# A second gathered tile made from single columns in the second layer too, with a transposed table built in the transition

## The edit

In the second layer, from round 2 on, the last tile of the block in slot 0 is left out of the gather and made from columns as in the first layer; TensorE transposes the columns beside the edge features of the block in slot 2, which in this layer run four blocks ahead. The table of columns for it is a transposed `x1`, which takes the place of the first layer's sums in `aggA`. The transition builds it: TensorE transposes the normalized rows of each chunk four chunks later (`turn_x1`), and ScalarE copies them into `aggA` (`keep_x1`). GpSimd now normalizes all four parts of a chunk, where it did three and ScalarE one. The permutation of nodes within a chunk moves from ScalarE's batch norm to the reading by TensorE. In the second layer the dense step reads `aggA`, so TensorE's `chunk_turn` and ScalarE's `input1` go.

```diff
-    COL_FROM = 5
+    COL_FROM = (5, 2)
+    COL_SLOT = (0, 2)
+    COL_LEAD = (-COL_FROM[0], ROUNDS - COL_FROM[0] - COL_FROM[1])
...
-    POOL_KN = 3
...
-        xT = aggB
+        xT = (aggB, aggA)
...
+        def column_round(layer, r):
+            return r + COL_LEAD[layer]
+        def columns_free(layer, r):
+            return r * RING + (layer * BLOCKS + COL_SLOT[layer] + 1)
...
# GpSimd
-                for k in range(POOL_KN):
+                for k in range(KN):
...
-            gather(1, x1, 0, ROUNDS, False)
+            gather(1, x1, 0, COL_FROM[1], False)
+            gather(1, x1, COL_FROM[1], ROUNDS, True)
...
# TensorE
-            def chunk_turn(layer, c, n):
...
-                    pe.wait_ge(ck_in_ready, c + 1)
-                    nc.tensor.matmul(to, Wn_s[:, :], aggB[:, chunk_cols(c)], start=True, stop=False)
-                    nc.tensor.matmul(to, Ws_s[:, :], ck_in[:, :], start=False, stop=True).then_inc(ck_mid_made, 1)
+                of_x, of_sums = ((W1_s, W1_s), (Ws_s, Wn_s))[layer]
+                nc.tensor.matmul(to, of_x[:, :], xT[layer][:, chunk_cols(c)], start=True, stop=False)
+                nc.tensor.matmul(to, of_sums[:, :], (aggA, aggB)[layer][:, chunk_cols(c)], start=False, stop=True).then_inc(ck_mid_made, 1)
...
-                        columns = layer == 0 and v % RING == 0 and not (isinstance(r, int) and r < COL_FROM)
+                        columns = v % RING == COL_SLOT[layer] and not (isinstance(r, int) and r < COL_FROM[layer])
...
+            def turn_x1(c, u):
+                v = u % 2
+                pe.wait_ge(yn_ready, c + (RING + 1))
+                pe.wait_ge(xT_ready, c + (XT_GROUPS - 1))
+                for k in range(KN):
+                    last = nc.tensor.transpose(ps_x1[v][0:D, k * PN:(k + 1) * PN], yn[:, u, k * D:(k + 1) * D],
+                                               ident[0:PN, 0:PN])
+                last.then_inc(x1_turned, 1)
...
# ScalarE
-            def input1(c, n):
...
-                if lag(c, 3):
-                    normalize_rest(c - 3, (u - 3) % RING)
+                if lag(c, RING):
+                    keep_x1(c - RING, u)
...
+            def keep_x1(c, u):
+                act.wait_ge(x1_turned, c + 1)
+                nc.scalar.copy(aggA[:, chunk_cols(c)].rearrange("d (p k) -> d p k", k=KN),
+                               ps_x1[u % 2][0:D, 0:CHUNK].rearrange("d (k p) -> d p k", k=KN)).then_inc(xT_ready, 1)
...
# VectorE
-                        by_columns = layer == 0 and u == 0 and h == 1 and not (plain or (isinstance(t, int) and t < COL_FROM))
+                        by_columns = u == 0 and h == 1 and not (plain or (isinstance(t, int) and t < COL_FROM[layer]))
...
-                        if layer == 0 and not plain:
+                        if not plain:
                             r, part = (t + 2, 0) if u == RING - 1 else (t + 1, u + 1)
-                            if not (isinstance(r, int) and not COL_FROM <= r < ROUNDS):
+                            if not (isinstance(r, int) and not COL_FROM[layer] <= r < ROUNDS):
                                 take_columns(part, r)
```

More of the change, by code:

```diff
@@ L185, in gnn_two_layers_kernel @@
         gx_bytes = gx[:, :].bitcast(u8)
-        xT_bytes = xT[:, :].bitcast(u8)
+        xT_bytes = [table.bitcast(u8) for table in (aggB, aggA[:, :])]
         xgT = sb("xgT", [D, P])
@@ L223, in gnn_two_layers_kernel @@
         ps_xT = bank[4:6]
+        ps_x1 = bank[2:4]
         ps_xg = ps_eaT[:, 2 * P:2 * P + D]
@@ L255, in gnn_two_layers_kernel @@
         xT_ready = sem("xT_ready")
+        x1_turned = sem("x1_turned")
         aggB_zeroed = sem("aggB_zeroed")
@@ L406, in issue, with gathered @@
                                        ).then_inc(self.landed[part], 16)
+        def column_round(layer, r):
+            return r + COL_LEAD[layer]
+        def columns_free(layer, r):
+            return r * RING + (layer * BLOCKS + COL_SLOT[layer] + 1)
+        def gathered(layer, t, h, u, columns):
+            if u == 0 and h == 1:
+                full, short = 16 * HALF, 16 * (HALF - 1)
+                before = layer * (COL_FROM[0] * full + (ROUNDS - COL_FROM[0]) * short)
+                if columns:
+                    return t * short + (before + COL_FROM[layer] * (full - short) + short)
+                return t * full + (before + full)
+            each = 16 * (HALF - (u == ROW_U and h == 1))
+            return t * each + (layer * ROUNDS * each + each)
         class SingleColumns:
@@ L413, in __init__, with issue @@
                 self.eng, self.copy, self.name, self.issued = eng, copy, name, 0
-            def issue(self, r, first, count, done):
+            def issue(self, table, r, first, count, done):
                 self.issued += 1
@@ L420, in issue @@
                     col = self.eng.snap(at[k], True, min_val=0, max_val=(N - 1) * 4)
-                    last = self.copy(xgT_bytes[:, (first + k) * 4:(first + k + 1) * 4], xT_bytes[:, ds(col, 4)])
+                    last = self.copy(xgT_bytes[:, (first + k) * 4:(first + k + 1) * 4], table[:, ds(col, 4)])
                 last.then_inc(done, 1)
@@ L425, in bytes_of, with permuted, by_node @@
             return table.rearrange("(o n) d -> o (n d)", o=1).bitcast(u8)
+        def permuted(t):
+            return t.rearrange("d (k p) -> d k p", k=KN)
+        def by_node(t):
+            return t.rearrange("d (p k) -> d k p", k=KN)
         def chunk_cols(c):
@@ L651, in normalize @@
                     pool.wait_ge(stored[u], uses_before(c, u))
+                    pool.wait_ge(x1_turned, c - (RING - 1))
                 pool.sem_inc(pool_waited, 1)
-                for k in range(POOL_KN):
+                for k in range(KN):
                     last = nc.gpsimd.tensor_scalar(yn[:, u, k * D:(k + 1) * D], y[:, u, k * D:(k + 1) * D],
@@ L659, in _ @@
             pool.sem_inc(idx_ready, RING)
-            gather(0, x, 0, COL_FROM, False)
-            gather(0, x, COL_FROM, ROUNDS, True)
+            gather(0, x, 0, COL_FROM[0], False)
+            gather(0, x, COL_FROM[0], ROUNDS, True)
             each_chunk(pool, normalize)
@@ L675, in _ @@
             pe.sem_inc(gy_free, 1)
-            for q, lead in ((lnst_ready, 1), (lnsd_ready, 2), (lnrs_ready, 2), (yn_ready, RING), (yn_ready_act, RING)):
+            for q, lead in ((lnst_ready, 1), (lnsd_ready, 2), (lnrs_ready, 2), (yn_ready, RING)):
                 pe.sem_inc(q, lead)
@@ L716, in turn_edges @@
                 if columns is not None:
-                    pe.wait_ge(xg_dve, columns * len(DVE_COLS) + (1 - COL_FROM) * len(DVE_COLS))
-                    pe.wait_ge(xg_act, columns + (1 - COL_FROM))
+                    pe.wait_ge(xg_dve, columns * len(DVE_COLS) + len(DVE_COLS))
+                    pe.wait_ge(xg_act, columns + 1)
                     nc.tensor.transpose(ps_xg, xgT[:, :], ident[0:D, 0:D])
@@ L800, in chunk_first_product @@
                 to = ps_ck[0:D, 0:CHUNK]
[L801 to L806, removed]
-                    pe.wait_ge(ck_in_ready, c + 1)
-                    nc.tensor.matmul(to, Wn_s[:, :], aggB[:, chunk_cols(c)], start=True, stop=False)
-                    nc.tensor.matmul(to, Ws_s[:, :], ck_in[:, :], start=False, stop=True).then_inc(ck_mid_made, 1)
+                pe.wait_ge(xT_ready, XT_GROUPS + CHUNKS if layer else groups)
+                pe.wait_ge(ck_out_ready, n + 1)
+                of_x, of_sums = ((W1_s, W1_s), (Ws_s, Wn_s))[layer]
+                nc.tensor.matmul(to, of_x[:, :], xT[layer][:, chunk_cols(c)], start=True, stop=False)
+                nc.tensor.matmul(to, of_sums[:, :], (aggA, aggB)[layer][:, chunk_cols(c)], start=False, stop=True).then_inc(ck_mid_made, 1)
             def chunk_last(layer, n):
@@ L835, in stage_of @@
                         r = t + v // RING
-                        columns = layer == 0 and v % RING == 0 and not (isinstance(r, int) and r < COL_FROM)
-                        turn_edges(v % RING, s, r + layer * ROUNDS, F, r if columns else None)
+                        columns = v % RING == COL_SLOT[layer] and not (isinstance(r, int) and r < COL_FROM[layer])
+                        turn_edges(v % RING, s, r + layer * ROUNDS, F, column_round(layer, r) if columns else None)
                     elif stages[ahead - n] is not None:
@@ L856, in one_round @@
                                 turn_x(n)
-                        if u in ((1, 2), (0, 1, 2))[layer]:
+                        if u in (1, 2):
                             with pe.If(rounds.due() >= rounds.next_chunk() + 1):
@@ L861, in one_round @@
                                 n = c + layer * CHUNKS
-                                if u == 0:
-                                    chunk_turn(layer, c, n)
                                 if u == 1:
@@ L868, in one_round @@
                                     rounds.chunk_done()
-                first = 0 if layer else XT_ROUNDS
+                first = 1 if layer else XT_ROUNDS
```

(88 more changed lines are left out.)

9 lines of the change are left out of this document (removed).

## What the kernel has to compute

```python
# layer 0
msg = relu(x[src] + edge_attr_32 @ We + be)
h = x + segment_sum(msg, dst)
h = relu(h @ W1 + b1) @ W2 + b2
x = layernorm(x + relu(batchnorm(h)))
# layer 1
w = relu(edge_attr_17 @ W1.T + b1) @ W2.T + b2
agg = segment_sum(w * x[src], dst)
x = layernorm(x + relu(x @ Ws.T + bs + agg @ Wn.T + bn))
```

## Where the time went without the edit

| what | value |
|---|---|
| time, median of 3 | 3858.83 us (3852.12 to 3862.08) |
| time of the profiled execution | 3852.38 us |
| span of its trace | 3850.5 us |
| POOL (GpSimd) busy | 2861.5 us (74%) |
| PE (TensorE) busy | 2574.5 us (67%) |
| DVE (VectorE) busy | 1656.1 us (43%) |
| ACT (ScalarE) busy | 789.7 us (21%) |
| DMA, mean rate | 57 GB/s |

### Its profile

How to read it: one execution, slowest core, us unless ns; L and a number is a source line. 1 busy time by engine, 2 the same in 40 slices (tenths; PEclk the granted TensorE clock), 3 DMA queues, 4 the chain that set the end, 5 groups by cost and what they waited for, 6 DMA issues and landing times.

```text
span 3850.5 us, 95581 instructions
## 1 busy us (share of the span) xinstructions
PE 2574.5 (67%) x15238; PEld 2141.2 (56%) x15239; DVE 1656.1 (43%) x8195; ACT 789.7 (21%) x2130; POOL 2861.5 (74%) x3085
## 2 busy tenths in 40 slices
PE   4665565556555555655558877877788787877776
PEld 3433333333333343433358777777777777777675
DVE  3355555555555555555513233323223323232332
ACT  2221121212112121211521111111112111211111
POOL 7777777777777777777577777777777777777775
PEclk8877777777788777777567677777777777777777
DMA  4322222222222222222322222222222222222221
GB/s 107 70 57 56 55 57 55 55 56 56 56 55 57 56 55 57 55 56 54 106 54 53 52 54 54 53 52 54 54 52 52 54 54 52 52 54 54 53 54 42
DMA packets 207889, 219.84 MB, mean 57 GB/s; under 512 B 96554, under 2 KB 159328, under 8 KB 207624
## 3 DMA queue, kind: packets, MB, share of 16 engines
q0 software_dynamic: 95808, 147.35, 19.4%
q1 hardware_dynamic: 100840, 68.05, 6.5%
q10 hardware_dynamic: 10976, 2.13, 0.4%
HBM read 207.61 MB, written 9.60 MB: 56 GB/s over the span
## 4 chain that ended last, share of the span: by engine, by line
POOL 33%; issue 25%; PE 10%; ACTq 9%; DVE 8%; DVEq 7%; SPq 4%; DMA 3%; ACT 1%; POOLq 0%
POOL g L642 33%; ACTq L405 7%; DVEq L418 4%; DVE xgT L421 4%; PE bank L751 3%; PE bank L762 3%; SPq L405 2%; PE bank L740 2%; DMA g<-in_x_dram,idx 1%; ACTq L403 1%; DVE g L1253 1%; DMA gx<-x_rows 1%; DVEq L363 1%; SPq L403 1%; PE bank L808 1%
## 5 line engine op out<-in xcount | busy, mean ns | idle before, releaser
L642 POOL DMA_INDIRECT g<-x_rows,idx x1519 | 1433.4, 944 | 469.0 <-issue 460.4
L642 POOL DMA_INDIRECT g<-in_x_dram,idx x1475 | 1393.0, 944 | 456.7 <-issue 444.3
L762 PEld LDWEIGHTS bank<-onehot,g 128*96 128x96 f32 x6272 | 817.7, 220 | 114.7 <-issue 108.0
L762 PE MATMUL bank<-onehot,g 128*96 128x96 f32 x6272 | 816.9, 302 | 6.3 <-issue 6.3
L751 PE MATMUL bank<-V_s,hT 97*128 97x96 f32 x3136 | 545.0, 340 | 365.5 <-DVE g L1253 254.2
L751 PEld LDWEIGHTS bank<-V_s,hT 97*128 97x128 f32 x3136 | 512.0, 251 | 411.0 <-DVE g L1253 266.7
L421 DVE COPY xgT<-spare 96x4 uint8 x4928 | 545.1, 197 | 445.0 <-issue 443.1
L1253 DVE TENSOR_TENSOR g<-bank,g 128x384 f32<-128x384 f32 x642 | 348.2, 553 | 824.2 <-DMA g<-x_rows,idx 615.1
L730 PE MATMUL bank<-be_rows,pick 128*128 128x384 bf16 x392 | 175.3, 447 | 677.7 <-DVE g L1253 511.2
L730 PEld LDWEIGHTS bank<-be_rows,pick 128*128 128x128 bf16 x392 | 44.9, 114 | 817.1 <-DVE g L1253 577.6
L1038 ACT ACTIVATE hT<-bank,cols 96x512 f32<-96x512 f32 x392 | 257.9, 681 | 1153.9 <-PE bank L740 753.6
(11 more groups left out here) (111 smaller groups left out, 1103.9 us busy)
## 6 DMA issues: line engine op xcount, KB each, us to landing
gx<-in_x_dram SPq DMA_DIRECT2D x3528, 0.4 KB
gx<-x_rows SPq DMA_DIRECT2D x3528, 0.4 KB
gx<-in_x_dram ACTq DMA_DIRECT2D x2744, 0.4 KB
gx<-x_rows ACTq DMA_DIRECT2D x2744, 0.4 KB
ea<-in_edge_attr_dram SPq DMA_DIRECT2D x196, 128.0 KB
g<-x_rows,idx POOLq DMA_INDIRECT x1519
g<-in_x_dram,idx POOLq DMA_INDIRECT x1475
ea<-in_edge_attr_dram SPq DMA_DIRECT2D x196, 68.0 KB
```

The costliest lines, as they stand in the source:

```text
L642: nc.gpsimd.indirect_dma_start(out=g[:, u, j * D:(j + 1) * D], out_offset=None, in_=table[:, :], in_offset=bass.IndirectOffsetOnAxis(ap=id ...
L762: last = nc.tensor.matmul(ps_agg[0:D, 0:WINDOW], g[:, u, j * D:(j + 1) * D], of[:, j, :], start=(j == 0), stop=(j == TILES - 1))
```

## A guess before measuring

VectorE was to become the second layer's bound: 15.7 us other work, 22.5 columns, 2.6 loop head, less about 0.5 overlap, about 40.3 us a round. That adds 75 us, the transition net about 3: 3935 us, range 3845 to 3980.

## Measured

Slower: a run takes 3.0% more time than it did.

The changed kernel took 3975.45 us (median of 4, 3972.99 to 3976.43) where the kernel before took 3859.51 us (3852.12 to 3862.08): a ratio of 1.0298, 95% interval 1.0285 to 1.0311. It is slower by some 116 us.

What follows compares the result with a forecast made beforehand.

Steps and rivals of the forecast that it cites:

- A round of VectorE: Second layer: VectorE becomes the bound at about 40.3 us a round, 1.6 us more than before.
- Columns: VectorE's copying of 112 columns in each second-layer round, put at 22.5 us per round from the first layer.
- The gap at the head of the loop: Before the copy of rel_far in the second layer, VectorE's gap was to grow by 2.6 us per round.
- VectorE's other work: Second-layer work of VectorE besides the columns: 325.3 us in 20.7 rounds, 15.7 us each.
- overlap: Overlap of neighbouring VectorE instructions may take about 0.5 us off the 40.8 us round.
- the rounds were to cost 75 us more: Second layer: 1.6 us more per round with VectorE as the bound, +75 us over 47 rounds.
- the wait for rows of the single DMAs: VectorE's second-layer wait of 10.9 us in 800, counted among waits for rows and left out of its other work.
- The forecast's other side: VectorE fits as its chunk waits overlap, the gather keeps its pace: about 3807 us; chance of faster 0.18.
- the shorter gather: One gather of 31 left out in 47 of 49 second-layer rounds: 37.4 us a round, 59 us less.
- The transition: Between the layers: a fourth normalization on GpSimd (10 us if on the path) and transposes, less removed work; net about +3 us.

## Afterwards

### Why the prediction was right in direction and cause, and short in size

**The main cause: VectorE became the bound of the second layer.** Its column copies take 22.1 us of each round (241.1 us busy and 191.8 us of issue before them, for 19.6 rounds in 800 us). VectorE's wait for gathered rows before the wide join went from 404.7 us in 800 to nothing, and the mean round went from 38.7 to 41.1 us (2011.9 us for 49 rounds). With the copies cut to 4 of 112, and all else of the change kept, the kernel took 3829 us, 0.6% faster than before; with the copies added to the full gather, and of the rest of the change only the new transition and dense step kept, it took 3929 us, 1.9% slower; those two alone, without copies, took 3859 us. The prediction said this: the tile taken from GpSimd would be paid for by VectorE, which had no room for it, as the first layer showed, where it waited 13.4 us of 800 for gathered rows.

**The sum, term by term.** A round of VectorE was forecast at 40.3 us and measured 40.9 us (2600 to 3400 us). Columns were put at 22.5 us a round and measured 22.1. The gap at the head of the loop, before the copy of rel_far, was to grow by 2.6 us a round and did: 86.2 us for 78 blocks is 4.4 us a round, against 1.8 before. VectorE's other work was put at 15.7 us a round with the old gap in it, less 0.5 us for overlap. Two waits in that order took 1.7 us a round more than forecast, and the rest of the work shrank by 1.3 us, more than the deduction; why it shrank is not shown. So that the sum came within 0.6 us is in part luck: errors on both sides offset each other. Over all 49 rounds the mean was 41.1 us.

**The terms that were mis-sized are the waits: the rounds were to cost 75 us more and cost 114 us.** The 15.7 us held VectorE's wait for ScalarE's square root as it was in the kernel before, 2600 to 3400 us:

```profile
L1195 DVE RECIPROCAL ck_lnrs<-ck_lnsd 125x4 f32<-125x4 f32 x11 | 2.0, 178 | 34.1 <-ACT ck_lnsd L950 34.1
```

That is 1.6 us a round. In the changed kernel it is 52.3 us in 800, 2.7 us a round, 5.2 us in each round with a chunk. And the wait for rows of the single DMAs, 10.9 us of 800 before, was to vanish with the wait for gathered rows, but it stayed at 14.0 us, 0.7 us a round. The waits inside the engine's order of work were carried over, or struck out, as if the change could not touch them. It did: with VectorE's copies alone the wait for the root was 2.7 us per chunk, with the whole new tile 5.2 us. When the end of the layer norm was moved behind the copies, so that they filled the wait, the ratio to the kernel before fell from 1.0298 to 1.0103, with every copy still made. Rounds without a chunk take some 37.2 us and rounds with one 44.6 us: the 7.4 us between them are most of a chunk's 3.1 us of work and 5.2 us of wait.

**What makes the square root late** is only partly settled. In the trace it stands behind 20 row DMAs on ScalarE's queue (6.5 us), and those begin after ScalarE has copied out the transposed columns, for which TensorE had waited on VectorE's last copies. ScalarE's own 16 copies are ruled out: without them the kernel took 3974 us. Issuing the row DMAs before the wait for the transpose shortened the wait for the root by 1.6 us per chunk, lengthened that for the single rows by as much, and left the time at 3979 us. So the hand-over seems to make a part of the wait; that this part costs the kernel time is not shown. Whether the root comes in time ahead of the row DMAs was not tried.

**The expected gain did not exist in full either.** The forecast's other side, 3807 us if VectorE fitted, priced the shorter gather at 59 us (and allowed 8 us for the transition, which elsewhere was put at 3). With the copies out of the way it was worth 30 us by the medians (3829 us against 3859 us with only the transition changed), and 39 us by their traces; the trace without the copies is that of the fastest of four executions (3820.6 us). The gather remained the bound without the copies, at 37.4 us a round from 2600 to 3400 us; over the layer it lost some 20 us to stalls, 14 us more than with only the transition changed, and the work behind the last gather took 25 us against 17.

**The transition** was put at +3 us net and measured 5.8 us by itself. In the trace of the changed kernel the second layer starts 11.0 us later, and the end after the last block is 4.3 us shorter. Of these, the transposing of the last chunk and ScalarE's copy of it, which are gone, took 2.1 us (1.06 and 1.03 us).

### What to carry to other kernels

Before work is moved from the bounding engine to one that looks half idle, write down that engine's order of work for one round, with issue, loop head and waits counted in: here an engine that was 43% busy over the whole execution had no room for 22 us in a round of 38.7 us. A wait inside that order can cost nothing while the engine is early: without the copies VectorE waited 72.1 us of 800 for the root, and the gather kept its pace. Once the engine is the bound, the wait costs time. A repair is to put independent work of the same engine behind the request and ahead of the wait, which here recovered two thirds of the loss, 84 us for 25 waits of some 5.2 us, and left the kernel 1.0% slower than before. And each wait is a term of its own: ask whether the change lengthens it, in the rounds where it stands.

### What the runs showed of the hardware

ScalarE's cost for a 500-column permutation depended on which side was strided, and in which memory. Both kernels copy 96 x 500 values from PSUM to SBUF with the same kind of permutation. The kernel before (2600 to 3400 us) read in order and wrote SBUF with a step of four values; the changed one (1870 to 1940 us) reads PSUM with a step and writes in order. The batch norm, from SBUF, went from a read with a step of four (1855 to 1945 us) to one in order. First the kernel before, in both views, then the changed one:

```profile
L940 ACT COPY ck_in<-bank 96x500 f32<-96x500 f32 x10 | 10.5, 1047 | 61.0 <-issue 61.0
...
L1055 ACT ACTIVATE shared<-aggA,shift_bn,scale_bn 96x500 f32 (+1 forms) x25 | 31.6, 1268 | 0.9 <-DVE shift_bn L1349 0.8
```

```profile
L1066 ACT ACTIVATE shared<-aggA,shift_bn,scale_bn 96x500 f32 (+1 forms) x25 | 20.0, 802 | 1.4 <-DVE shift_bn L1352 0.8 <-PE bank L914 0.6
L1077 ACT COPY aggA<-bank 96x500 f32 (+1 forms) x25 | 14.1, 563 | 10.5 <-PE bank L902 10.5
```

The copy took 1047 ns with the stepped write and 563 ns with the stepped read from PSUM; the batch norm took 1268 ns with a stepped read from SBUF and 802 ns without. The Trainium skill, SBUF — State Buffer, section Door 1: The DMA port swizzle, says in its note on the 16-byte lines of SBUF that each access which crosses to a new line pays a penalty, and gives four fp32 values as how far one can stride for free. A step of four fp32 values is 16 bytes, so that every access goes to a new line. The trace agrees with the penalty, some 0.47 us for 500 such accesses on the reading side and 0.48 us on the writing side; a step of four values itself was not free here.
